# A graph network's edge statistics: one turn a batch later, one pair of scans behind the last add

### Which function is being tuned?

```python
def _gat_layer(x, src, dst, W_i, a_src_i, a_dst_i, b_i):      # three times
    h = (x @ W_i).reshape(n, H, C)
    e = leaky_relu(es[src] + ed[dst], 0.2)
    m = segment_max(e, dst)
    p = exp(e - m[dst])
    out = segment_sum(p / denom[dst] * h[src], dst)
...
out1 = jax.ops.segment_sum(edge_attr, col, num_segments=n)    # the edge statistics
mx   = jax.ops.segment_max(edge_attr, col, num_segments=n)
```

### What was edited?

In each group of attention 1 and 2, TensorE's second turn of the first half comes after batch 6 instead of batch 5, ScalarE's copy of it and its placing of the second half come ahead of its fourth quarter of picks instead of its third, and VectorE's scans of the second half come after batch 7 instead of batch 6.

```diff
@@ ScalarE, act_group
                         if n < STATS_LAYERS and q == 2:
                             scan_copy(n, g, 0, 0)
+                        if n < STATS_LAYERS and q == 3:
                             scan_copy(n, g, 0, 1)
                             scan_place(n, g, 1)
                         if ahead and q == 3:
@@ TensorE, pe_group
-                        if n < STATS_LAYERS and m in (4, 5):
-                            scan_turn(n, g, 0, m - 4)
+                        if n < STATS_LAYERS and m in (4, 6):
+                            scan_turn(n, g, 0, m // 2 - 2)
@@ VectorE, dve_group
-                        if n < STATS_LAYERS and m in (2, 6):
+                        if n < STATS_LAYERS and m in (2, 7):
                             scan_edges(n, g, m // 4)
```

### What did one profiled run look like?

How to read it: one execution, slowest core, us unless ns; L and a number is a source line. 1 busy time by engine, 2 the same in 40 slices (tenths; PEclk the granted TensorE clock), 3 DMA queues, 4 the chain that set the end, 5 groups by cost and what they waited for, 6 DMA issues and landing times.

```text
span 8630.5 us, 128887 instructions
## 1 busy us (share of the span) xinstructions
PE 5494.8 (64%) x33764; PEld 4408.2 (51%) x33764; DVE 5269.3 (61%) x12448; ACT 4625.7 (54%) x8432; POOL 4944.5 (57%) x5153
## 2 busy tenths in 40 slices
PE   4999989964666656665466665656535555555557
PEld 3777756643555555554355555555534444444444
DVE  6888841135666666666466666666655555555555
ACT  3555510025666666665566666666635555555554
POOL 2000030017777777774677777777667777777770
PEclk9999999975555555555555555555555555555558
DMA  3333335514444444443444444444433333333331
GB/s 104 139 137 141 157 135 193 187 39 129 125 128 124 130 122 124 128 124 88 107 124 130 123 131 121 125 129 123 109 84 84 90 84 85 88 84 89 84 84 33
DMA packets 600502, 985.17 MB, mean 114 GB/s; under 512 B 330886, under 2 KB 454492, under 8 KB 560780
## 3 DMA queue, kind: packets, MB, share of 16 engines
q1 hardware_dynamic: 216924, 540.94, 18.4%
q0 software_dynamic: 163376, 356.21, 17.7%
q10 hardware_dynamic: 219648, 81.82, 3.6%
HBM read 755.78 MB, written 222.74 MB: 113 GB/s over the span
## 4 chain that ended last, share of the span: by engine, by line
PE 29%; DVE 19%; DVEq 15%; POOL 15%; issue 14%; DMA 5%; ACT 3%; ACTq 0%; POOLq 0%; SPq 0%
PE bank L1060 14%; POOL arena L707 13%; DVEq L1383 12%; DVE acc L2050 9%; PE bank L1295 6%; DMA arena<-row_table,staged_idx 4%; PE bank L1084 3%; DVE bank L2006 2%; DVE arena L2037 2%; DVEq L2050 2%; PE bank L1223 1%; ACT pick_dist L883 1%; DVEq L2042 1%; PE bank L1366 1%; PE bank L1235 1%
## 5 line engine op out<-in xcount | busy, mean ns | idle before, releaser
L707 POOL DMA_INDIRECT arena<-row_table,staged_idx x4980 | 4701.2, 944 | 1693.8 <-issue 1465.6
L1295 PE MATMUL bank<-arena 128*128 128x136 f32 x9984 | 2461.0, 426 | 1025.4 <-DVE acc L2050 906.0
L1295 PEld LDWEIGHTS bank<-arena 128*128 128x128 f32 x9984 | 2184.5, 314 | 1201.7 <-issue 1201.4
L2050 DVE TENSOR_TENSOR acc<-acc,bank 128x136 f32 x4992 | 1476.5, 296 | 1084.3 <-issue 794.4
L883 ACT ACTIVATE pick_dist<-col,dst_local 128x128 bf16<-128x128 f32 x4992 | 1520.6, 387 | 21.1 <-PE bank L1295 20.3
L1060 PE MATMUL bank<-arena 128*128 128x385 bf16 (+1 forms) x7448 | 1324.7, 327 | 32.5 <-DVE arena L1600 16.5
L1060 PEld LDWEIGHTS bank<-arena 128*128 128x128 bf16 x7448 | 701.7, 98 | 453.7 <-issue 21.3
L649 POOL TENSOR_TENSOR arena<-acc,node_stat 128x896 f32 x14 | 23.6, 1684 | 1560.8 <-POOLq L661 941.6
L913 ACT CAST staged_idx<-src_of 128x32 int32<-128x32 f32 x153 | 33.3, 218 | 1638.1 <-DMA arena<-row_table,staged_idx 1638.1
L1251 PE MATMUL bank<-ident,arena 128*32 128x128 f32 x624 | 161.6, 414 | 1102.0 <-DVE arena L1972 1102.0
L2037 DVE TENSOR_TENSOR arena<-arena,bank 128x528 f32<-128x528 f32 x1248 | 831.9, 687 | 0.3
(11 more groups left out here) (371 smaller groups left out, 5451.6 us busy)
## 6 DMA issues: line engine op xcount, KB each, us to landing
arena<-dst_rows SPq DMA_DIRECT2D x156, 1024.0 KB
cell_rows<-arena SPq DMA_DIRECT2D x75, 1568.0 KB, 5.1
arena<-cell_rows SPq DMA_DIRECT2D x75, 1568.0 KB, 6.6
edge_stats<-x_mem ACTq DMA_DIRECT2D x416, 192.0 KB
arena<-row_table,staged_idx POOLq DMA_INDIRECT x4980
x_mem<-in_edge_attr SPq DMA_DIRECT2D x208, 192.0 KB
x_mem<-segment_flags SPq DMA_DIRECT2D x416, 96.0 KB
arena<-change_rows SPq DMA_DIRECT2D x312, 64.0 KB
```

The lines of the kernel that those rows point to most:

```text
L707: pool.indirect_dma_start(gathered[:, at, :], None, table, bass.IndirectOffsetOnAxis(staged_idx[:, at:at + 1], 0)).then_inc(att_gathered[n ...
L1295: mm = pe.matmul(region(k)[:, 0:ROW], pick[:, k, :], gathered[:, b * GROUP + k, :], start=True, stop=True)
L2050: done = dve.tensor_tensor(row, row, region(m * BATCH + k), ALU.add)
```

### What were the times without the change?

| | |
|---|---|
| time, median of 3 runs | 8629.7 us (8629.35 to 8632.4) |
| the profiled execution's own time | 8632.28 us |
| its span | 8630.5 us |
| busy: PE, DVE, ACT, POOL | 5494.8, 5269.3, 4625.7, 4944.5 us |
| mean granted TensorE clock | 0.653 of full |

### What was predicted before the run?

The prediction took GpSimd's issuing of gathers to bound the first two attention stages. Zero from each of 104 groups and 0 within 2 us per stage at the ends gave 8629.5 us, range 8620 to 8640.

### Did it help?

The kernel needs nearly the same time, 0.22% more.

| | before | after |
|---|---|---|
| time, median of 24 runs each | 8630.56 us | 8649.05 us |
| lowest, highest | 8624.45, 8633.51 | 8643.32, 8655.24 |
| the profiled execution's own time | 8632.28 us | 8651.83 us |
| its span | 8630.5 us | 8650.0 us |

The ratio of after to before is 1.0022, 95% interval 1.0016 to 1.0029: the kernel became slower by 18.5 us, where no change was forecast.

A forecast was written before the change was run, and what follows sets the result against it.

The forecast's parts named there:

- GpSimd sets the pace of the steady groups: First two attention stages: GpSimd issues a gather every 1.25 us, a group of 32 takes 40 us whatever other engines do.
- The scans, first sums and first adds come about 3 us later, out of VectorE's wait of 5.63 us for the group's last gather: Each group: scans end about 2.1 us later, next group's first sums and adds up to about 3 us, within VectorE's wait.
- The gather's landing still comes last, at an unchanged distance from its issue, so each group gives zero: Steady groups: the gather's landing at 3222 still comes last, GpSimd's order doesn't move; the 104 groups give zero each.
- The sums free the gathers' buffers ten microseconds and more ahead of use: Steady groups: sums of the group before last free gather buffers ten microseconds and more ahead, so gathers aren't held up.
- The ends of the stages, 0 within 2 us each: Ends of both stages: overlap gains perhaps 1 us, last group may lose 0.5 to 1 us; 0 within 2 us each.
- The way to a slower kernel that was named, an excess of 1.4 us on each of 104 groups,: Later scans, turns and copies total 7 us instead of 3: 146 us, time 8776 us; slower by over 0.2%: chance 0.04.

### Why was the prediction wrong?

The forecast was no change, 8629.5 us within 8620 to 8640. Measured were 8649.05 us against 8630.56 us, ratio 1.0022 (1.0016 to 1.0029).

**GpSimd sets the pace of the steady groups: right.** A gather leaves every 1.25 us, and a group of 32 takes 40 us. Of 18.5 us lost, the gathers' stretches lost only 6.0 and 2.5 us in the profiled executions.

**The scans, first sums and first adds come about 3 us later, out of VectorE's wait of 5.63 us for the group's last gather: right in kind, and nearly in size.** The wait per group fell from 5.2 to 3.1 us, so the delay that the order itself makes was 2.1 us.

**The gather's landing still comes last, at an unchanged distance from its issue, so each group gives zero: this is the step that failed, and the main cause.** The landing did come last, but 3 us later. The forecast followed the delay through TensorE's turns and sums, but not to the load of `dst_rows` that TensorE's last scores release. That load is 1 MB, and the burst of DMA work that it opens, with the stores of the statistics and the gathers held up, ends about 8 us after its issue. Before, it was issued 7.8 us ahead of the group's last gather, so the burst was over just when that gather set out. With the scans behind the last add it was issued 2.4 us ahead. Beside the load the gathers moved no data for some 3 us, until 1.8 us after the last one's start, and the time from the last gather to the scores grew from 2.7 to 5.7 us. The late scores delay the next load again, so 2.1 us of longer chain became a lag of 5.3 us behind the gathers. With the changed order and half of that load the scores came 2.7 us after the gather again, and the kernel took 8636.5 us: 12.5 of 18.5 us came back. With the old order the same half load gained nothing (8631.4 us). With the scans alone moved the kernel took 8655.9 us, with only the turn and the copy moved 8631.5 us, so the scans are what released the load late. With the load released 2.5 us earlier, by doing the scores ahead of the turn, it took 8640.0 us; it still met the last gather, as SP issues it behind loads that wait for the moved scans.

The Trainium skill, page "DMA: Bandwidth & Descriptors", section "Queues, rings and completion order", says that each DMA engine goes round-robin among the queues that have work for it, a packet at a time. In the 10 us from 2500 us of the kernel after, in which the load and the last gathers were both in flight, both queues moved data, 1.53 MB on SP's (q1) and 0.49 MB on that of the gathers (q0). The rows give each queue's packets, MB and share of the 16 engines:

```profile
q1 hardware_dynamic: 760, 1.53, 48.9%
q0 software_dynamic: 232, 0.49, 17.7%
```

But they didn't take turns throughout. From 2502.5 to 2505.5 us all 118 packets, 0.90 MB, were SP's, while gathers that had started at 2501.36 and 2502.61 moved nothing. Whether the gathers' packets weren't ready for the DMA engines yet, or were ready and stood back, no run here shows.

**The sums free the gathers' buffers ten microseconds and more ahead of use: wrong at the group's first batch.** In a group before, its first sums started 8.7 us ahead of the gather that needs them (3212.16 and 3220.85). A group's first gather needs the first sums of the group two before it, and follows the last gather of the group between by 1.25 us. Those sums' first add had stood 6.0 us ahead of it in the median; the lag left 0.9 us, and some gathers waited, the longest 0.9 us beyond its 1.25. This is how a delay off GpSimd's path got onto it.

**The ends of the stages, 0 within 2 us each: wrong, +6.6 and +6.4 us, two thirds of the loss.** The forecast costed the changed order inside the last two groups, where it was right: from the last scores to the rescaling it saved 0.7 us. It took the time at which VectorE arrives there as given. But the last group's scores wait for no gather (the idle time before them was 0.18 us), so whatever lag the steady groups carry, hidden there by the wait, is paid at the end: the last scores of attention 1 came 17.7 us after its last gather instead of 12.7. With the old order in the last eight groups alone the ends were 128.0 and 136.8 us, as before the change, and the kernel took 8637.7 us. A further 1.8 us at the end of attention 1 came from ScalarE's exponential behind the copies of the last turns.

**The way to a slower kernel that was named, an excess of 1.4 us on each of 104 groups,** was not how it went: the delay never exceeded the wait in full, it ended at the edge of GpSimd's pace, and the ends paid.

It stays open why the move of the scans alone measured 7 us above the full change (the intervals overlap), and why the gathers moved no data beside the load.

### What carries over to other kernels?

Follow a delay to the transfers that it releases, not only to the next instructions: here a big load whose burst ended just when the last small one set out had no slack, though VectorE waited 5 us a group. A wait that is hidden in a pipelined loop is slack only while the loop runs; in the last iterations nothing hides it, and each stage pays the lag once. A wait that two late events bound (here the one before the scores) can't show that both moved; measure from the issue of the transfer that it ends on.

### What did the runs show of the hardware?

- An indirect gather's time from its start on GpSimd to the first use of its data was 2.7 us with no load beside it and 5.6 to 5.8 us with a 1 MB load issued 2.4 us ahead of it; half a load (512 KB) issued 5.3 us ahead left it at 2.7 us.
- While the packets of a 1 MB load from SP's queue moved (from 1.0 to 5.4 us after its issue), the gathers on GpSimd's queue moved no data for 3.0 to 3.4 us, in the median groups before and after, and for 1.5 to 1.8 us beside 512 KB.
- GpSimd's pitch of gathers (the mean of the gaps under 1.26 us) wasn't the same in every execution: 1.2483 us in the profiled executions before, after and with half of the load in the changed order, 1.249 us in two others, and 1.2506 to 1.2507 us in the three with the scans alone, the turn alone and the scores first. Over 4980 gathers the ends of that span are 12 us apart, so single executions can't be compared to less, and for the small differences the medians and the gaps between gathers were used.
